# Eight code values read from SBUF instead of PSUM by 112 predicated copies

### Which function is being tuned?

```python
# x (8, 256, 1024), codebook (8,), weight (1024, 1024), scale_log (1024, 8, 1), A (64, 1024), B (1024, 64), all f32
delta = B @ A * (32.0 / 64)
cb = codebook / clip(max(abs(codebook)), 1e-8)
scale = exp(scale_log)
normalized = (weight + delta).reshape(1024, 8, 128) / scale
idx = searchsorted((cb[:-1] + cb[1:]) * 0.5, normalized, side='left')
w_q = (cb[idx] * scale).reshape(1024, 1024)
out = x + x @ (w_q + delta).T
```

### What does the change do?

The tensor that holds the eight normalised code values gets 128 x 8 elements of SBUF instead of the first eight columns of PSUM bank 7. It is still filled once, by the same copy, and the predicated copies still read one element of it in each partition, repeated over 512 columns. The mask and the destination of these copies lie in SBUF before and after.

```diff
-    BANK_D, BANK_C = 6, 7
+    BANK_D = 6
...
-        codes = acc[:, BANK_C, 0:C]
+        codes = sb("codes", [P, C])
...
                     nc.vector.copy_predicated(
                         quant[:, p % CODES, c, :], masks[:, (TH * p + k) % MASKS, c, :].bitcast(I32),
-                        acc[:, BANK_C, k + 1:k + 2].to_broadcast([P, OH])).then_inc(s_pick, 1)
+                        codes[:, k + 1:k + 2].to_broadcast([P, OH])).then_inc(s_pick, 1)
...
-            nc.vector.tensor_copy(codes, cb[:, :]).then_inc(s_codes, 1)
+            nc.vector.tensor_copy(codes[:, :], cb[:, :]).then_inc(s_codes, 1)
```

### Where does the old version spend its time?

How to read it: one execution, slowest core, us unless ns; L and a number is a source line. 1 busy time by engine, 2 the same in 40 slices (tenths; PEclk the granted TensorE clock), 3 DMA queues, 4 the chain that set the end, 5 groups by cost and what they waited for, 6 DMA issues and landing times.

```text
span 261.1 us, 2731 instructions
## 1 busy us (share of the span) xinstructions
PE 206.0 (79%) x824; PEld 155.6 (60%) x824; DVE 145.4 (56%) x220; ACT 106.8 (41%) x125; POOL 127.3 (49%) x98
## 2 busy tenths in 40 slices
PE   0393100236999899869979999999999999999994
PEld 0241000013767567538768888888888888888883
DVE  3963155899999999999997252122221222212211
ACT  3536343398979798997933011010110101101000
POOL 6319053789999999999870304330303303033000
PEclk9999999999999999999999999999999999999999
DMA  5652434783732343243000434322323123211111
GB/s 125 138 146 94 130 102 121 198 151 112 172 89 81 80 122 89 73 160 123 0 0 0 177 147 140 127 76 99 117 84 116 68 97 117 85 40 40 40 72 49
DMA packets 39769, 26.09 MB, mean 100 GB/s; under 512 B 19024, under 2 KB 35408, under 8 KB 39760
## 3 DMA queue, kind: packets, MB, share of 16 engines
q1 hardware_dynamic: 35536, 21.80, 28.8%
q10 hardware_dynamic: 4224, 4.19, 4.8%
HBM read 13.41 MB, written 8.39 MB: 83 GB/s over the span
## 4 chain that ended last, share of the span: by engine, by line
PE 46%; POOL 26%; SPq 14%; issue 6%; DMA 4%; ACT 1%; DVE 1%; POOLq 0%
PE acc L353 16%; PE acc L354 15%; PE acc L355 15%; SPq L190 10%; POOL quant L201 7%; POOL quant L199 7%; POOL wl L214 7%; POOL quant L208 4%; DMA xraw<-in_x_dram 4%; SPq L227 3%; POOL norm L776 2%; ACT masks L462 1%; SPq L255 1%; DVE out_sb L634 0%; SPq L234 0%
## 5 line engine op out<-in xcount | busy, mean ns | idle before, releaser
L353 PE MATMUL acc<-wh,xh 128*128 128x512 f32 x256 | 102.2, 399 | 6.5 <-POOL wl L214 3.7
L354 PE MATMUL acc<-wl,xh 128*128 128x512 f32 x256 | 100.2, 391 | 0.0
L355 PE MATMUL acc<-wh,xl 128*128 128x512 f32 x256 | 100.1, 391 | 0.0
L678 DVE COPY_PREDICATED quant<-masks,acc 128x512 f32<-128x512 int32 x112 | 72.3, 739 | 1.1 <-ACT masks L462 0.8
L780 POOL TENSOR_TENSOR xl<-xT,xh 128x1024 fp32r<-128x1024 f32 x12 | 28.7, 2388 | 85.7 <-ACT xh L446 85.7
L720 DVE COPY out_sb<-acc 128x512 f32<-128x512 f32 (+1 forms) x26 | 17.9, 690 | 89.0 <-PE acc L355 81.7
L462 ACT ACTIVATE masks<-norm,nthr 128x1024 f32<-128x1024 f32 x56 | 62.2, 1149 | 12.1 <-DVE quant L634 9.3
L353 PEld LDWEIGHTS acc<-wh,xh 128*128 128x128 f32 x256 | 48.4, 189 | 22.0 <-POOL wl L214 6.0
L355 PEld LDWEIGHTS acc<-wh,xl 128*128 128x128 f32 x256 | 48.4, 189 | 10.3
L354 PEld LDWEIGHTS acc<-wl,xh 128*128 128x128 f32 x256 | 48.4, 189 | 9.4
L446 ACT CAST xh<-xT 128x1024 fp32r<-128x1024 f32 x12 | 12.6, 1051 | 93.8 <-DVE xT L634 91.0
(11 more groups left out here) (67 smaller groups left out, 101.1 us busy)
## 6 DMA issues: line engine op xcount, KB each, us to landing
out_dram<-out_sb SPq DMA_DIRECT2D x30, 256.0 KB, 2.0
wraw<-in_L_cond_weight_dram SPq DMA_DIRECT2D x32, 128.0 KB, 4.4
quant<-lowest SPq DMA_DIRECT2D x8, 512.0 KB, 4.8
xraw<-in_x_dram ACTq DMA_DIRECT2D x32, 128.0 KB
xraw<-in_x_dram SPq DMA_DIRECT2D x24, 128.0 KB
masks<-in_x_dram SPq DMA_DIRECT2D x8, 128.0 KB
norm<-in_L_cond_lora_A_dram SPq DMA_DIRECT2D x2, 256.0 KB, 4.2
out_dram<-xT SPq DMA_DIRECT2D x2, 256.0 KB, 2.0
```

Source lines behind the costliest of these rows:

```text
L353: nc.tensor.matmul(acc[:, bank, :], hi, wh[:, q, :], start=first, stop=False)
L354: nc.tensor.matmul(acc[:, bank, :], hi, wl[:, q, :], start=False, stop=False)
L355: return nc.tensor.matmul(acc[:, bank, :], lo, wh[:, q, :], start=False, stop=last)
L678: nc.vector.copy_predicated(quant[:, p % CODES, c, :], masks[:, (TH * p + k) % MASKS, c, :].bitcast(I32), acc[:, BANK_C, k + 1:k + 2].to_b ...
```

### How long did it take before?

| what | value |
| --- | --- |
| time, median of 3 | 264.29 us |
| span of the profiled execution | 261.1 us |
| PE busy | 206.0 us (79%) |
| DVE busy | 145.4 us (56%) |
| POOL busy | 127.3 us (49%) |
| ACT busy | 106.8 us (41%) |
| the 112 predicated copies, busy | 72.3 us, 739 ns each |
| chain that ended last | PE 46%, POOL 26%, DMA queue of SP 14% |

### What was predicted before the run?

VectorE and GpSimd, both full, would take turns on one path to SBUF: 9.5 us more for each of seven pairs, some 66 us, less about 3 us; 264.3 + 63 is 327 us, range 303 to 343.

### Faster or slower?

The edit cost 20.1% of the run time.

After the change the kernel takes 317.25 us (median of 4 runs, 316.33 to 317.52) against 264.27 us before (4 runs). The ratio is 1.2013, 95% interval 1.198 to 1.2047: 53 us slower. The profiled execution has a span of 315.3 us, 54.2 us longer than before.

The account below looks back on a forecast made before the run.

Parts of the forecast that it names:

- The cause: Predicated copies with codes in SBUF: VectorE and GpSimd hold one path to SBUF in turn; slower, chance 0.87.
- way to a faster kernel: Repeated single element not a second stream: copies fall from 739 towards 673 ns, about 260 us; chance of faster 0.09.
- The price of a pair: Weight work of one pair, VectorE and GpSimd in turn: 21.5 us instead of 12, 9.5 us more.
- the plain sum: Per pair, VectorE's 9.5 us of copies and about 1.2 of add, plus GpSimd's about 10.8: 21.5 us.
- the train of 14 copies: VectorE's predicated copies after the low-rank add, taken as 9.5 us of path time for a pair.
- fixed starts: Starts of VectorE's and GpSimd's instructions may overlap, making the time shorter than 327 us; no size given.
- About 3 us were to come back: After the weights are ready, TensorE has less left over: about 3 us back.
- The first pair was to add little: Start of the kernel: the first pair waits for its loads and adds little to some 66 us.

Follow-up runs that it names:

- the four other kernels: GpSimd's weight work replaced by fills, codes in SBUF 261.7 us, in PSUM 260.09; GpSimd's multiply and add cut to 64 columns, SBUF 293.47, PSUM 260.22.

### Why the direction was right and the size a little too large

The forecast was 327 us (303 to 343) with slower as by far the likeliest; measured were 317.25 us.

**The cause was named rightly.** The forecast read it from the kernel before: VectorE's low-rank add reads two operands from SBUF, and a small GpSimd add under it took 1.19 us instead of 0.32, while predicated copies with their codes in PSUM held up nothing. The main cause of the 53 us is this: with the codes in SBUF every one of the 112 copies reads two operands from SBUF, and VectorE and GpSimd then take turns instead of running side by side. With GpSimd's weight work replaced by fills that write SBUF and read nothing, the kernel took 261.7 us with the codes in SBUF and 260.09 us with them in PSUM: 1.6 us were left of the 53.

The Trainium skill (SBUF — State Buffer, section "Who interferes with whom") states that a VectorE instruction with two SBUF inputs contends with a GpSimd instruction that reads SBUF, and not with one that only writes it. These runs agree: the copies take 1152 ns beside GpSimd's reading instructions and 765 ns beside its fills.

**An operand that repeats one element counts as a second stream.** The forecast's way to a faster kernel was that it might not, for 260 us. It did: the copies read one element of each partition over 512 columns, and were held up as the add is.

**The price of a pair was set too high.** The forecast laid the engines' times end to end, 21.5 us for a pair, 9.5 us more than the 12 us of before, and counted seven pairs, 66 us. Measured were 19.1 us for a pair against 11.8, so 7.3 us more. The step that failed is the plain sum: where the engines alternate, one of GpSimd's 512-column instructions and the copy in its turn take 1.78 us in the mean (eight of them between 84.5 and 102.7 us), not 1.94 us (its own 1.29 and a copy's 0.65), so about 0.2 us of each turn overlaps; with nine turns in a pair that is some 1.8 of the 2.4 us. Another 0.4 us or so comes from the train of 14 copies that the forecast took, 9.50 us, where another one of the kernel before took 9.03. The forecast had said that fixed starts may overlap, without taking it off. With GpSimd's multiply and add cut to 64 columns the kernel points the same way: the cut should have given 3.9 us a pair and gave 3.3.

**Two smaller terms were put down wrongly.** About 3 us were to come back after the last weights, since TensorE would have less left over; instead 1.6 us more were needed, for 527 matmuls left instead of 520. There was little to come back: of the 520, 480 belong to the ten token tiles that TensorE leaves until all weights are made (10 tiles, 16 chunks, 3 matmuls), and at least 33 of the 36 for the last pair's two chunks and the six early tiles have to wait for the last weights too. That leaves seven, or 1.6 us. (The row that the forecast took for this stretch begins at 132 us, 8 us before the last weights.) And the way from the last copies to the last weights, which was not in the sum, became 4.4 us longer: VectorE makes the last pair's weights and waits 4.1 us for GpSimd, one of whose instructions for the pair before took 6.86 us instead of 1.3 behind the last copies. The first pair was to add little, and that held: the second pair's low-rank add comes at 45.91 us after 45.93 before, and GpSimd's first multiply at 57.12 instead of 54.69 us. The late weights add up so, each as after less before:

| stretch | us |
| --- | --- |
| to the add of the third pair (67.01 - 60.36) | 6.7 |
| to the add of the eighth (90.6 - 59.0; five pairs, three short and two long) | 31.6 |
| to the end of the last copies (25.2 - 15.2) | 10.0 |
| to the last weights (9.9 - 5.5) | 4.4 |
| sum, before rounding | 52.6 |

The first row holds 2.4 us of the first pair, in which one copy took 2.88 us beside GpSimd's subtraction for x; the rest arose in the first copies of the second pair, beside GpSimd's work on the first.

**What stays open.** TensorE's granted clock, 1.00 throughout before, is 0.74 in the mean in several of the stretches in which it waits for weights, and 0.68 from 182 to 192.65 us (1.00 after that). In that last stretch it seems to have cost the 1.6 us above: matmuls start 0.43 us apart from 184 to 189.2 us and 0.23 us apart behind that, and at 0.23 us throughout some seven more could have been done by 192.65 us. That is an estimate from these starts and the times at which the weights came (183.88 and 188.88 us). Elsewhere no run takes the clock apart; VectorE waited only 3.7 us in all for masks, and TensorE was starved in these stretches, so there is little room for it to have cost much. The fills, too, differ from the instructions that they replaced in more than reading: they have no operand and write another tensor. Whether a GpSimd instruction with a single SBUF operand would hold the copies up as these with two did was not tried.

### What carries over to other kernels?

Before an operand of a busy VectorE instruction moves from PSUM to SBUF, count what else it reads from SBUF and look whether GpSimd reads SBUF at the same time: if both hold, the two engines' times nearly add up (19.1 us for a pair here) where they overlapped (11.8 us), even for an operand of one element in each partition. The trace of the kernel before already shows it: look for a GpSimd instruction that is longer than its sisters, and for what VectorE runs beside it. Then lay the busy times of both end to end for one step of the pipeline; here that was 13% above the measured step (21.5 against 19.1 us).

### What did the runs show of the hardware?

The turns are not given one by one in every case. In the kernel after, GpSimd's multiply starts at 114.16 us while copies run back to back, and gets no turn until the train is over, though one copy lasts only 0.7 us. The copies in two windows (count, shortest/median/longest ns, first and last start):

```profile
L678 DVE COPY_PREDICATED quant<-masks,codes x5: 708/733/737, 113.4 to 115.9; 128x512 f32<-128x512 int32 x5
```

```profile
L678 DVE COPY_PREDICATED quant<-masks,codes x4: 706/707/712, 115.9 to 117.7; 128x512 f32<-128x512 int32 x4
```

Every copy that started in those 4 us ran at its full pace (706 to 737 ns), and GpSimd's instruction took 5.34 us instead of 1.3. Yet at 57.12 us a multiply that also came into a running train had its turn behind one copy and took 1.64 us. In other stretches the two alternate, as around 90 us, where GpSimd is never idle and each of its 512-column instructions takes 1.7 to 1.8 us:

```profile
84.51 1.73 POOL L199 TENSOR_TENSOR quant<-quant,scale 128x512 f32<-128x512 f32 x1
86.31 1.80 POOL L201 TENSOR_TENSOR quant<-quant,delta 128x512 f32<-128x512 f32 x1
88.19 0.66 POOL L208 TENSOR_TENSOR quant<-quant,ident 128x64 f32<-128x64 f32 x1
88.81 1.72 POOL L214 TENSOR_TENSOR wl<-quant,wh 128x512 fp32r<-128x512 f32 x1
```

The Trainium skill (SBUF — State Buffer, section "SBUF: two separate sides") says that whichever of the two starts first has the ports for the whole instruction and that the other waits. The alternating stretches fit that. The train goes further: GpSimd waited there through several instructions of VectorE, and not only through the one that was under way. What decides who is next was not tried.

A second operand in SBUF is not the only thing that makes VectorE wait. The one copy that fills the codes reads a single SBUF operand; the change made its output SBUF too, and it takes 1.29 us in the kernel after, where it took 0.15 before (start, duration, instruction; after, then before):

```profile
22.69 1.29 DVE L692 COPY codes<-cb 128x8 f32<-128x8 f32 x1
```

```profile
22.62 0.15 DVE L692 COPY acc<-cb 128x8 f32<-128x8 f32 x1
```

A GpSimd subtraction for x was at work beside it in both (from 21.60 to 23.96 us after, from 21.12 to 23.47 us before). In the four other kernels the same copy took 1.00 and 1.03 us into SBUF and 0.15 us, twice, into PSUM. What sets it apart from the transposes, which also go from SBUF to SBUF and kept their 1.23 us beside GpSimd, was not tried.
